# Expert tiles of 128 slots with stationary tokens and a delayed down product; a reordered shared stage

## The edit

A tile has 128 slots. The tokens are stationary and 352 weight columns move, so that gate and up each fill one bank with slots on partitions; the product of both is turned on TensorE, split, and used for the down product during the next tile. The gather of a tile waits for the turn of the one before it, as before. An expert's weight split is spread through its first tile, and each expert has at least two tiles. In the shared stage the held group moves from the last place to the second, the chosen expert rows are added to a group ahead of its own down product, the identity is kept from the attention stage, the wait for the stores to `routed` moves to GpSimd behind the barrier, and the first loads are issued within the expert stage.

```diff
+    full_t = [bank(f"ps_t{n}", [P, GT]) for n in range(2)]
+    ps_t = [full_t[n][:, 0:HT // 2 * ST].rearrange("p (k s) -> p k s", k=HT // 2) for n in range(2)]
+    ps_g, ps_u, ps_h, ps_y = (bank("ps_" + n, [P, GT]) for n in "guhy")
...
-    def each_expert(eng, start, tile):
+    def each_expert(eng, head, tile):
         def one(e, n):
...
+            first = 0 if isinstance(e, int) and e == 0 else eng.value_load(keep["bounds"][0:1, bass.ds(e, 1)], min_val=MIN_TILES, max_val=NTILES - 1 - MIN_TILES)
+            last = eng.value_load(keep["bounds"][0:1, bass.ds(e + 1, 1)], min_val=MIN_TILES, max_val=NTILES - 1)
+            if isinstance(e, int) and e == 0:
+                tile(first, n)
+                first = first + 1
+            head(e, first, n)
+            with eng.Fori(first + 1, last) as j:
                 tile(j, n)
-        with eng.Fori(0, NE // 2 - 1) as pair:
...
+        for n in range(2):
+            one(n, n)
+        with eng.Fori(1, NE // 2 - 1) as pair:
             for n in range(2):
                 one(2 * pair + n, n)
         for n in range(2):
             one(NE - 2 + n, n)
+    def tiles_in_all(eng):
+        return eng.value_load(keep["bounds"][0:1, NE:NE + 1], min_val=NE * MIN_TILES, max_val=NTILES - 1)
...
+        sp.wait_ge(a_wlo, SI)
+        sp.wait_ge(a_t_mm, HT)
+        keep["load_ahead"](sp)
...
+        def tile(j, n):
+            sp.wait_ge(y_done, j + 2)
+            sp.dma_start(routed[bass.ds(j * ST, ST), :], y[:]).then_inc(stored, 16)
+        def head(e, j, n):
+            tile(j, n)
             if exists(e + 2):
                 sp.wait_ge(lo_done, NPARTS * (e + 2))
                 load(e + 2)
...
+        each_expert(sp, head, tile)
         for n in range(2):
             sp.wait_ge(a_stored[n], 16 * ((SI - n + 1) // 2))
-        keep["load_ahead"](sp)
-        alone(sp, stored, 16 * total + 16, consts, 8)
...
         def gather(j):
-            pool.tensor_copy(now[:], token_of[:, bass.ds(j * SB, SB)]).then_inc(now_done, 1)
+            pool.tensor_copy(now[:], token_of[:, bass.ds(j, 1)]).then_inc(now_done, 1)
+            if began(j):
+                alone(pool, t_mm, 2 * j, ids_done, 1)
             alone(pool, now_done, j + 1, ids_done, 1)
-            for s in range(SB):
-                pool.indirect_dma_start(out=rows[:, s, :], out_offset=None, in_=attn,
-                                        in_offset=bass.IndirectOffsetOnAxis(ap=now[:, s:s + 1], axis=0)).then_inc(rows_in, 16)
+            pool.indirect_dma_start(out=rows[:], out_offset=None, in_=attn,
+                                    in_offset=bass.IndirectOffsetOnAxis(ap=now[:, 0:1], axis=0)).then_inc(rows_in, 16)
         gather(0)
...
+        total = tiles_in_all(pool)
+        with pool.Fori(0, total) as j:
+            pool.wait_ge(rows_in, 16 * (j + 1))
             gather(j + 1)
-
...
+                if began(j):
+                    act.wait_ge((half_u, u_mm)[a], j)
...
+        def h_high(j):
+            act.wait_ge(ht_mm, j)
+            act.wait_ge(y_mm, j)
+            for w, t in chunks():
+                act.activation(h_hi[w, t, :], ps_h[w, :].rearrange("p (t s) -> p t s", s=ST)[:, t, :], ACT.Copy).then_inc(hhi_done, 1)
+        def copy_y(j):
+            act.wait_ge(y_mm, j + 1)
+            act.wait_ge(stored, 16 * j)
+            act.activation(y[:], ps_y[:], ACT.Copy).then_inc(y_done, 1)
+        def gate(j):
+            act.wait_ge(g_mm, j + 1)
+            if began(j):
+                act.wait_ge(h_done, j)
+            act.activation(silu[:], ps_g[:, 0:I], ACT.Silu).then_inc(silu_done, 1)
+        def tile(j, n):
+            gate(j)
+            if began(j):
+                h_high(j)
+            x_high(j + 1)
+            if began(j):
+                copy_y(j)
+        def head(e, j, n):
+            gate(j)
+            if began(j):
+                h_high(j)
             if exists(e + 1):
...
+                split(e + 1, 1 - n, (0,))
             x_high(j + 1)
...
+            if exists(e + 1):
+                split(e + 1, 1 - n, (1,))
+            if began(j):
+                copy_y(j)
+            if exists(e + 1):
+                split(e + 1, 1 - n, (2, 3))
...
+        def h_low(j):
+            dve.wait_ge(hhi_done, 2 * j + 1)
+            for w, t in chunks():
+                dve.tensor_tensor(h_lo[w, t, :], ps_h[w, :].rearrange("p (t s) -> p t s", s=ST)[:, t, :], h_hi[w, t, :],
+                                  ALU.subtract).then_inc(h_split, 1)
+        def times_up(j):
+            dve.wait_ge(silu_done, j + 1)
+            dve.wait_ge(u_mm, j + 1)
+            if began(j):
+                dve.wait_ge(ht_mm, j)
+            dve.tensor_tensor(h_f[:], silu[:], ps_u[:, 0:I], ALU.mult).then_inc(h_done, 1)
+        def tile(j, n):
+            if began(j):
+                h_low(j)
+            x_low(j + 1)
+            times_up(j)
+        def head(e, j, n):
+            if began(j):
+                h_low(j)
+            x_low(j + 1)
+            times_up(j)
             if exists(e + 1):
                 split(e + 1, 1 - n)
...
+        def up_tile(n, k, ps, mm, half=None):
+            terms = [(m, l, r) for m in range(HT) for l, r in ((x_hi, hi), (x_hi, lo), (x_lo, hi))]
+            for c, (m, l, r) in enumerate(terms):
+                last = nc.tensor.matmul(ps[:, 0:I], l[:, m, :], r[n][k][:, m, :], start=(c == 0), stop=(c == len(terms) - 1))
+                if half and c == len(terms) // 2 - 1:
+                    last.then_inc(half, 1)
+            last.then_inc(mm, 1)
+        def turn_h(j):
+            pe.wait_ge(h_done, j)
+            pe.wait_ge(h_split, 2 * j)
+            for t, (at, width) in enumerate(IT):
+                last = nc.tensor.transpose(ps_h[0:width, t * ST:(t + 1) * ST], h_f[:, at:at + width], ident[:])
+            last.then_inc(ht_mm, 1)
+        def down_tile(j, n):
+            pe.wait_ge(h_split, 2 * j + 2)
+            pe.wait_ge(y_done, j)
+            for t, (_, width) in enumerate(IT):
+                w = slice(0, width)
+                for m, (l, r) in enumerate(((h_hi, hi), (h_hi, lo), (h_lo, hi))):
+                    last = nc.tensor.matmul(ps_y[:], l[w, t, :], r[n][2][w, t, :], start=(t == 0 and m == 0), stop=(t == NI - 1 and m == 2))
+            last.then_inc(y_mm, 1)
+        def tile(j, n, before=None):
+            pe.wait_ge(xlo_done, 2 * (j + 1))
+            if began(j):
+                pe.wait_ge(silu_done, j)
+            up_tile(n, 0, ps_g, g_mm)
+            if began(j):
+                turn_h(j)
+            turn(j + 1)
+            up_tile(n, 1, ps_u, u_mm, half_u)
+            if began(j):
+                down_tile(j, n if before is None else before)
+        def head(e, j, n):
             alone(pe, lo_done, NPARTS * (e + 1), consts, 8)
...
+            tile(j, n, n if isinstance(e, int) and e == 0 else 1 - n)
+        pe.wait_ge(lo_done, NPARTS)
+        each_expert(pe, head, tile)
+        total = tiles_in_all(pe)
+        turn_h(total)
+        down_tile(total, 1)
...
+    HELD_AT = 1
+    NG = NTOK // GT
     TOPK = 2
+    ADD_AT = NI - GB - 2
+    HELD_ADDS = (2, 3, NI - 4, NI - 3)
...
+    RING = 3
+    y = keep["ahead"]["y"]
+    h_up = [y[:]] + [sb(f"h_up{n}", [P, GT], f32)[:] for n in range(1, RING)]
...
+    def places(eng, group, held_group):
         group(0)
-        with eng.Fori(1, NG - 1) as g:
-            group(g)
+        held_group()
+        group(HELD_AT + 1)
...
+        def exchange(p):
+            for s in range(GB):
+                if not isinstance(p, int) or p:
+                    store_block(p - 1, s)
+            for s in range(GB):
+                load_residual(p, s)
+        def load_held(t):
+            if t >= RING:
+                sp.wait_ge(h_split, NI * HELD_AT + t - RING + 1)
+            sp.dma_start(h_up[t % RING], held[t * P:(t + 1) * P, :]).then_inc(h_in[t % RING], 16)
+        def group(p):
+            if more(p):
+                sp.wait_ge(t_mm, HT * (full(p) + 1))
+                load_rows(sp, keep["ahead"], attn, tokens(p + 1 if not isinstance(p, int) or p else HELD_AT + 1))
+            exchange(p)
+        def group_held():
+            for s in range(GB):
+                store_block(HELD_AT - 1, s)
+            for t in range(RING, NI):
+                load_held(t)
+                if t - RING < GB:
+                    load_residual(HELD_AT, t - RING)
         for t in range(2, NI):
             sp.wait_ge(w_lo, 2 * (t - 1))
             load_chunk(sp, keep["ahead"], sw_gate, sw_up, sw_down, t)
...
+            if t == 3:
+                group(0)
+                sp.wait_ge(slot_done, 1)
+                for k in range(RING):
+                    load_held(k)
...
+        written = pool.value_load(keep["bounds"][0:1, NE:NE + 1], min_val=1, max_val=keep["tiles"] - 1)
+        alone(pool, keep["routed_stored"], 16 * written + 16, t_mm, 1)
...
+        split_gu(0)
         x_high(0)
-        split(0)
+        split_d(0)
...
```

(234 more changed lines are left out.)

185 lines of the change are left out of this document (74 added, 111 removed).

## What the kernel has to compute

```python
x = hidden_states                       # 4096 x 512, from the attention
probs = jax.nn.softmax(jnp.einsum('bsh,eh->bse', x, gate_w), axis=-1)
top_w, top_i = jax.lax.top_k(probs, K)  # K = 2 of E = 8
top_w = top_w / jnp.sum(top_w, axis=-1, keepdims=True)
...
g = jnp.einsum('bsh,ehi->besi', x, w_gate)      # I = 352
u = jnp.einsum('bsh,ehi->besi', x, w_up)
h = jax.nn.silu(g) * u
expert_out = jnp.einsum('besi,eih->besh', h, w_down)
moe_out = jnp.einsum('besh,bse->bsh', expert_out, combine)
sh = jax.nn.silu(x @ sw_gate) * (x @ sw_up)     # IS = 1408
shared_out = sh @ sw_down
shared_gate = jax.nn.sigmoid(x @ shared_gate_w)
return moe_out + shared_out * shared_gate       # added to the input rows
```

## Where the time went without the edit

| what | before |
|---|---|
| median of 3 runs | 2041.2 us (2037.2 to 2042.45) |
| profiled execution, its own time | 2043.55 us |
| its span | 2041.7 us |
| TensorE busy | 1917.3 us (94%) |
| granted clock of TensorE, mean | 0.976 |
| first expert tile | up products from 821.88 us; down products from 837.75 us, after a wait of 4.87 us for their halves |
| granted clock and TensorE busy, 860 to 1310 us (experts) | 1.00; 450.00 of 450 us |
| the same, 1320 to 1330 us (boundary) | 0.66; 0.72 of 10 us |
| the same, 1330 to 1340 us | 0.67; 5.85 of 10 us |
| first shared up product | 1337.59 us, after a wait of 3.59 us for the weights' low half |
| the same, 1360 to 2000 us (shared) | 1.00; 634.86 of 640 us |
| last matmul ends | 2024.98 us |

### Its profile

The page is one execution under the profiler, slowest core; times in us unless marked ns, Lnnn a source line. Parts: engine busy times, 40 slices in busy tenths (PEclk is TensorE's granted clock), DMA queues, the critical chain, the costliest instruction groups (busy, mean ns, idle before and its releaser), DMA issues. The chain is left out here.

```text
span 2041.7 us, 28543 instructions
## 1 busy us (share of the span) xinstructions
PE 1917.3 (94%) x10324; PEld 1413.6 (69%) x10325; DVE 1022.2 (50%) x1661; ACT 705.0 (35%) x1276; POOL 657.9 (32%) x476
## 2 busy tenths in 40 slices
PE   4999999999999769899999999889999999999995
PEld 2444444444444357799999999878888888888874
DVE  3777777777777259343444443243433324242434
ACT  1566666666666522232233332231010101010000
POOL 3577776677765526111111111100101001010101
PEclk9999999999999879899999999989999999999998
DMA  6786667667663062432333322252302112130204
GB/s 124 111 132 103 106 126 110 108 101 131 104 98 60 19 235 91 148 125 82 109 120 125 111 80 78 90 163 73 103 22 82 42 60 66 37 102 1 93 17 154
DMA packets 117886, 196.17 MB, mean 96 GB/s; under 512 B 11280, under 2 KB 43024, under 8 KB 117808
## 3 DMA queue, kind: packets, MB, share of 16 engines
q1 hardware_dynamic: 106768, 158.98, 34.7%
q0 software_dynamic: 11040, 36.18, 6.1%
HBM read 100.71 MB, written 43.25 MB: 71 GB/s over the span
## 5 line engine op out<-in xcount | busy, mean ns | idle before, releaser
L382 DVE TENSOR_REDUCE maxcol<-ps_m 128x1 f32<-128x512 f32 x512 | 342.4, 683 | 180.8 <-PE ps_m L525 172.6
L321 ACT ACTIVATE e<-ps_e 128x512 f32<-128x512 f32 x512 | 297.4, 597 | 190.9 <-PE ps_e L520 189.5
L1289 POOL DMA_INDIRECT s_chosen<-routed,s_slot_now x64 | 61.5, 961 | 619.5 <-DVE s_total L1393 608.2
L126 POOL TENSOR_TENSOR e<-e 128x2048 f32<-128x2048 f32 x64 | 224.9, 3515 | 98.8 <-ACT e L321 98.8
L1347 DVE TENSOR_TENSOR s_h_f<-s_silu,s_ps_u 128x512 f32<-128x512 f32 x77 | 53.0, 688 | 394.3 <-PE s_ps_u L1419 344.6
L520 PE MATMUL ps_e<-qside,kside 98*128 98x512 f32 x512 | 242.0, 475 | 8.8 <-ACT e L321 7.8
L520 PEld LDWEIGHTS ps_e<-qside,kside 98*128 98x128 f32 x512 | 96.5, 189 | 212.7 <-ACT e L321 175.5
L525 PE MATMUL ps_m<-kside,qside 97*128 97x512 f32 x512 | 216.4, 428 | 16.4 <-DMA qside<-row_mask 13.5
L1315 ACT ACTIVATE s_silu<-s_ps_g 128x512 f32<-128x512 f32 x77 | 46.0, 598 | 531.3 <-PE s_ps_g L1419 531.3
L1016 DVE TENSOR_TENSOR e_h_f<-e_silu,e_ps_h 128x256 f32<-128x256 f32 (+1 forms) x108 | 45.1, 418 | 249.7 <-ACT e_silu L857 249.7
L1430 PE MATMUL s_ps_y<-s_d_hi,s_h_hi 128*128 128x512 f32 x352 | 139.6, 396 | 9.0 <-DVE s_h_lo L1367 9.0
(11 more groups left out here) (233 smaller groups left out, 4276.0 us busy)
## 6 DMA issues: line engine op xcount, KB each, us to landing
routed<-e_y SPq DMA_DIRECT2D x36, 512.0 KB, 2.8
kside<-q_hi SPq DMA_DIRECT2D x64, 256.0 KB
qside<-qm_hi SPq DMA_DIRECT2D x64, 256.0 KB
x_f<-in_x SPq DMA_DIRECT2D x16, 512.0 KB, 3.8
kside<-q_lo SPq DMA_DIRECT2D x32, 256.0 KB
qside<-qm_lo SPq DMA_DIRECT2D x32, 256.0 KB
attn<-xo SPq DMA_DIRECT2D x32, 256.0 KB, 3.7
keep_rows<-attn SPq DMA_DIRECT2D x8, 1024.0 KB, 5.6
```

What stands on the lines that cost most here:

```text
L126: eng.tensor_tensor(into, into, e[k + 1][:, heads, :], ALU.add).then_inc(done, 1)
L321: act.activation(e[kb][:, g, :], ps_e[g % 2][:, :], ACT.Exp, scale=SCALE).then_inc(e_done, 1)
L382: dve.reduce_max(maxcol[par][:, g * KB + kb:g * KB + kb + 1], ps_m[g % 2][:, :], AX.X).then_inc(max_done, 1)
L1289: pool.indirect_dma_start(out=chosen[k][s % 2][:], out_offset=None, in_=routed, in_offset=bass.IndirectOffsetOnAxis(ap=slot_now[:, k, s:s ...
```

## On the chip

Change in run time: -2.3%.

The kernel after takes 1994.49 us, median of 4 runs (1985.78 to 2000.18), against 2040.11 us for the kernel before in the same comparison. The ratio is 0.9769, 95% interval 0.9738 to 0.9799: 46 us faster. The profiled execution is the slowest of the four, 2000.18 us with a span of 1998.4 us; its first 50 us, in the attention stage, ran at a granted clock of 0.71 where the profile of before has 1.00.

What follows compares the result with a forecast made beforehand. TensorE was taken to bound the expert and shared stages; gains of 32 + 8 + 7 + 12 + 2 = 61 us, against a 5 us charge for gathers, gave 1985 us, range 1963 to 2008.

Steps and rivals of the forecast that it cites:

- Tile cost: Expert stage: a tile of 128 slots takes 6.75 us on TensorE, with 0.163 us for each up product of 352 columns.
- Number of tiles: Expert stage: 36 tiles of 256 slots become about 68 of 128, 459 us for 491, 32 us less, mostly from less padding.
- Held waits: Shared stage: held products wait 9.0 us for their halves; moved where others cover their loads, they give 7 us.
- end of the kernel: Behind the last matmul: of 17 us of additions, gathers and the store about 5 us should stay, 12 us less.
- Boundary: Between expert and shared stages: waits of 9.3 us for the identity and 3.6 us for first weights; 8 us less.
- First and last tile: Expert stage: the first tile's 4.9 us wait for halves goes, a draining last tile gives about 3 us back; 2 us less.
- Gathers: Expert stage: a gather has one short tile to land in, landing takes up to 7.4 us beside weight loads; 5 us charged.
- the terms of the forecast for them (32, 2 and 5 us): Expert tiles: 32 us less for 68 smaller tiles, 2 us less at first and last tile, 5 us charged for gathers.
- The rival: Expert stage: gathers set the pace, 8.7 us a tile, 592 us for 68, kernel about 2113 us; slower was given 0.04.

## Review

### Why the prediction was right, and where it missed

The forecast was 1985 us, range 1963 to 2008, faster; 1994.49 us was measured. The main cause of the 46 us is twofold, and each part was taken back alone: with the whole shared stage of before, the new kernel takes 2017.4 us (23 us more), and with the tiles of each expert rounded up to even numbers, as much padding as before, 2019.2 us (25 us more). So about half comes from the new shared stage and half from four tiles of padding left out. The form of the tile, stationary tokens and 352 moving columns, pays nothing by itself: with equal padding the expert tiles take 509.0 us, for 498.7 before. The two parts are not quite the whole account. Against the 10.3 us that the form costs there stand 4.6 us of the boundary, which the shared stage of before did not take back because the first loads were still issued early, and a stretch ahead of the expert tiles that is 3 to 8 us shorter in all profiles of the new expert stage, for a cause that stays open.

Point by point:

- Tile cost, forecast 6.75 us with 0.163 us for a product of 352 columns: right. It is 6.71 us and 0.16 us. Interpolating between the distances of starts at 256 and 512 columns worked. Per 128 slots the gate and up products fall from 4.29 us (36 of 0.119) to 3.93 us, but seven transposes take 0.68 us where four took 0.40, so that 6.8 us become 6.71 and no more.
- Number of tiles, forecast 68: 68. That most of the expert gain is padding is shown by the run with 72 tiles: all of it is.
- Held waits 7 us, end of the kernel 12 us: the shared matmuls take 7.1 us less and the end 13.3 us less, and with the shared stage of before put back 6.0 and 13.5 us of that return. Both right.
- Boundary, forecast 8 us less: it is 8.5 us less, but not for the reason given, which makes the number luck. The forecast named the kept identity and the wait for the last store, now off TensorE's path. With both of these in place and only the first loads issued behind the last tile, as before, the boundary is 15.8 us for 17.0 before: the wait for the identity, 9.3 us, is replaced by one of 7.65 us for the rows of the first group. With the loads early and the identity made again it is 12.4 us. So it takes both, and the larger part, 7.3 us, hangs on the early loads, which the sum did not name.
- First and last tile, forecast 2 us less (a wait of 4.9 us gone, 3 us given back for a draining last tile): this did not come. The wait for halves in the first tile is gone, but waits of 5.7 and 1.1 us for gathered rows stand in the first tiles, and the last tile waits 1.8 us for its halves.
- Gathers, charged with 5 us: this is the term that was mis-sized. TensorE waits 17.1 us for gathered rows in nine waits. The expert tiles took 487.4 us where 68 x 6.71 = 456 us was due, 31 us more, and are 11.3 us shorter than before where the terms of the forecast for them (32, 2 and 5 us) make 29. The forecast had the right mechanism, a landing of over 7 us beside a weight load against a tile of 6.7 us, but took a charge without working it out. A gather has one tile for its chain: from the turn 1.28 us to the issue, then the landing. Beside an expert's weights that is 1.28 + 7.4 us (1090.6 to 1098.0 us in the trace), 2.0 us over the 6.7 us of a tile, and the wait there is 2.03 us; at the other experts it is 1.2 to 2.2 us. In the first tile only the 12 gate products lie between two turns, and the landing is 8.0 us: a wait of 5.7 us.
- That the loads cause the six later waits was shown from both sides. With a third of the bytes loaded for experts 2 to 7, these waits (10.2 us) are gone, and the kernel takes 1981.8 us. With a second buffer for gathered rows they are gone as well, and it takes 1980.3 us, 14 us less than the kernel after. Both runs narrow the spread too: 14 us between the runs of the kernel after, 2.2 us and 6.5 us in these.
- The form without these waits: the run with a third of the bytes takes 470.7 us for 68 expert tiles; four more at 6.71 us would make 497.5 us, an estimate, for 498.7 before. So even then the form by itself is about even.
- The rival, gathers that set the pace of every tile (2113 us), did not come: the landing is 3.4 us in the median, and nine of the 69 turns wait.

A wait can cost more than its length here. This is the granted clock after the six later waits, in the order of time (windows of the kernel after: us; busy us with number of instructions of PE, PEld, DVE, ACT, POOL; then granted clock, DMA share, GB/s):

```profile
858.00:864.00 6.00, 6.00 (x36) 5.59 (x35) 1.28 (x3) 1.48 (x4) 1.15 (x2) 1.00 0.19 62
914.00:920.00 6.00, 6.00 (x26) 5.40 (x25) 1.28 (x3) 1.05 (x3) 1.15 (x2) 0.72 0.16 44
978.00:984.00 6.00, 6.00 (x37) 5.59 (x36) 1.28 (x3) 1.65 (x4) 1.15 (x2) 1.00 0.23 73
1041.00:1047.00 6.00, 6.00 (x25) 5.55 (x25) 1.28 (x3) 1.25 (x3) 1.15 (x2) 0.72 0.16 46
1098.00:1104.00 6.00, 6.00 (x25) 5.54 (x26) 1.28 (x3) 0.77 (x2) 1.33 (x3) 0.72 0.16 51
1162.00:1168.00 6.00, 6.00 (x36) 5.60 (x35) 1.28 (x3) 1.37 (x3) 1.20 (x3) 1.00 0.22 65
```

The waits before them were 1.44, 1.95, 1.23, 2.20, 2.03 and 1.32 us. After the three shorter ones the clock stays at 1.00, 2.4 GHz; after the three longer ones it is 0.72 over six microseconds, part of it at 1.2 GHz, and TensorE gets through 25 or 26 matmuls instead of 36. By these rows the three cost about 5 us beyond their length (three times 6 us, less the 0.72 granted), an estimate. Together with the 10.2 us of waits, and the 1.5 us by which the waits in the first tiles differ, that is close to the 16.7 us by which the expert tiles of the run with a third of the bytes are shorter. It is not the length alone that decides, however. In the profile of the kernel with the shared stage of before, the clock stays at 1.00 after a wait of 2.00 us; in that with the first loads issued late, it stays at 1.00 after one of 2.06 us and falls after one of 1.85 us:

```profile
854.00:860.00 6.00, 6.00 (x35) 5.58 (x35) 1.27 (x3) 1.38 (x4) 1.15 (x2) 1.00 0.19 58
```

```profile
910.00:916.00 6.00, 6.00 (x35) 5.61 (x36) 1.28 (x3) 1.37 (x3) 1.33 (x3) 1.00 0.15 44
1094.00:1100.00 6.00, 6.00 (x26) 5.61 (x25) 1.27 (x3) 1.21 (x3) 1.15 (x2) 0.73 0.15 44
```

The weight loads and the gather meet like this (DMA view of the kernel after, 1082 to 1103 us, by issue: count, KB each, median us to landing):

```profile
e_raw_g<-in_w_gate SPq DMA_DIRECT2D x1, 704.0 KB, 5.0
e_raw_u<-in_w_up SPq DMA_DIRECT2D x1, 704.0 KB, 6.5
...
e_raw_d<-in_w_down SPq DMA_DIRECT2D x1, 512.0 KB, 7.9
...
e_rows<-attn,e_now POOLq DMA_INDIRECT x3, 3.6
```

SyncE issues the four loads from 1088.5 us, GpSimd the gather at 1090.6 us, and its rows are there only at 1098 us, about when the loads are through. The Trainium skill, "DMA: Bandwidth & Descriptors", section "Queues, rings and completion order", says that an engine takes turns between its queues, one whole packet from each. This trace agrees as far as a gather that lands in 3.4 us in the median and in 7.4 us beside the 2.1 MB of these loads (8.0 us in the first tile, where loads for the shared stage are under way too); it does not show the turns themselves. None of the sum above rests on it.

What stays open: the wait of about 5 us in the first tile was not removed by any run (4.6 us was its least, with the shared stage's loads issued late), the changes within the shared stage were not taken back one by one, and what shortens the stretch ahead of the first expert tile was not tested; it lasted 821.9 us before and 814.2 to 819.2 us in the six profiles of the new expert stage.

### What to carry to other kernels

Halving a tile halves the time in which its loads may land: before doing it, compare the longest landing in the trace, beside the largest load that can meet it, with the new tile's time, and give the small load a second buffer if it does not fit. When a tile is made smaller, count separately what padding saves and what the instruction form saves; here the first was 25 us and the second nothing. When one wait is removed, look for the one that stands behind it: with the identity kept and the loads late, the boundary waited for rows instead and took 15.8 us, for 17.0 before. And look behind the last matmul: putting a unit of work with its own loads and additions second instead of last, and adding the gathered rows ahead of the down product, together took 13 us from the end.

### What the runs showed of the hardware that was not expected

A single wait of TensorE of about 2 us inside an otherwise busy stretch can be followed by a fall of the clock, but is not always. In the kernel after, the clock went to 0.72 over the next six microseconds after waits of 1.95, 2.03 and 2.20 us, and stayed at 1.00 after 1.23, 1.32 and 1.44 us. In the kernels of the other runs it stayed at 1.00 after waits of 1.86, 1.87, 2.00 and 2.06 us and fell after 1.85, 2.06, 2.07 and 2.54 us. What else decides is not shown.
